# Four residual graph networks on one core: the turn between batch pairs reordered, and the lift's split product packed from three passes into two

## The chip, the cores and the metric

One NeuronCore of a Trainium2 chip runs the kernel. The metric is device time in microseconds, from the start to the end of one execution; lower is better.

## The reference

Eight graphs of 1024 nodes with 64 features each, and a dense 1024 x 1024 adjacency for every graph, go through four small graph networks one after the other. Each network's output is added to its input and normalized over the features. Cut to what is computed:

```
x = layernorm(x + tanh([x, A x] W1 + b1) W2 + b2)         # network 0
x = layernorm(x + A (x W) + b)                            # network 1
h = x W_embed                                             # network 2: three layers
for i in 0, 1, 2:  h = relu(A (h Wl[i] + bl[i]))
x = layernorm(x + (h W_proj + b_proj) * mask)
h = x                                                     # network 3: three layers
for i in 0, 1, 2:  h = relu(A (h W_i + b_i))
x = layernorm(x + (h W_out + b_out) * mask)
```

All is float32. The products with the adjacency A are most of the work: eight per graph.

## The kernel before

**Batches and stages.** The eight graphs are taken in four pairs (`PAIRS`); `s` is 0 or 1 inside a pair, `u` the pair. A graph goes through eight aggregations `k` = 0 to 7, each one product with its adjacency. TensorE's order is `ORDER`: aggregation k of batch 0, then k of batch 1, then k+1 of batch 0. A `stage` (line 814) is one aggregation of one batch, into which the small dense layers of the batch before it in the order are set at two places, `DENSE_AT` (line 54), counted in matmul steps. So the vector engines have about one aggregation's time to turn one batch's result into the next stationary operand. Stage (k, s) below means aggregation k of batch s.

**Precision by splitting.** float32 operands are split into a rounded high part and a low part of the fast matmul type (fp32r). The adjacency of a batch has 1 MB quarters (`SLOTS`, index j): SyncE loads a quarter into `raw` (line 258), ScalarE rounds it into `a_hi` (line 386), VectorE subtracts for `a_lo` (line 528). There is one `raw` for both batches, so a quarter is loaded for the next batch once TensorE's aggregation 0, which reads `raw` directly in full float32 (line 779), and the split are done with it. An aggregation with 64 features ("narrow", k = 1, 2, 5) has 32 matmuls: two terms for 8 chunks `c` and 2 column halves `h`; the others have 48. Aggregation 0 has 16 steps of two fp32 passes.

**Normalization** (`norm`). VectorE adds the residual (line 593 or 590), ScalarE squares (428), VectorE sums (599), ScalarE takes the root (433), VectorE the reciprocal (610) and the product (613), ScalarE rounds (439) and VectorE subtracts (534) for the next stationary operand `stat`; all of it in two halves of 4 chunks. GpSimd adds the bias to the residual `xn` (332, 353).

**The lift** (k = 2 and 5). The aggregated features are split into `feat_hi` (ScalarE, 407) and `feat_lo` (VectorE, 541) and multiplied by the lifting weights in three passes of 512 columns for each half (`feature_layer`, 699; `split_terms`, 703): high by high, low features by high weights, high features by low weights. Rows 0 to 63 of the aggregated result belong to the stationary operand's high part, rows 64 to 127 to its low part.

**The turn** is what lies around the change from pair u to pair u+1. SyncE's queue there is: all quarters of batch 0 of the next pair, the inputs, all quarters of batch 1 of the next pair (`load_raw(1, u + 1)`, line 306), then the store of batch 0 (307), mask and features, the store of batch 1. Both results leave from one buffer, `spare`; before the second is written there, VectorE waits for the first store (line 605), and what is queued behind that wait on VectorE is the centering of the next x, the first quarter of `a_lo` and the normalization `norm(0, 0, u + 1)`. ScalarE's queue in the turn (lines 501 to 515): the last norm, `take_messages` (396), one quarter of `a_hi`, the tanh table, tanh (456), the sqrt table, one quarter, `norm(0, 0)`, `take_messages` of batch 1, the tanh table again, two quarters, then tanh of batch 1 and the sqrt table (load_table is line 423). After tanh comes the product with W2 on TensorE (734).

**At the start** SyncE loads x, the first adjacency, weights, and the second adjacency in that order, and VectorE makes the difference weights for the lifts (643 to 655) before it centers W2.

Of the kernel before, what the change touches and what calls it, by code (L numbers as in the profile page):

```python
# [53 lines left out]
DENSE_AT |= {(0, 0): (4, 6), (0, 1): (5, 11), (7, 1): (6, 6), (1, 0): (5, 16), (1, 1): (5, 16)}  # L54
# [13 lines left out]
def graph_networks(nc: bass.Bass, x, x_feat, adj_t, mask, weights, whole, biases, out):  # L68
    with ExitStack() as ctx:
# [16 lines left out]
        feat_lo = sb("feat_lo", [P, N], F32R)  # L86
# [13 lines left out]
        w_lo = sb("w_lo", [P, N_LIFT], F32R)  # L100
# [5 lines left out]
        eps = sb("eps", [P, 1])  # L106
# [47 lines left out]
        feat_lo_ready = sem("feat_lo_ready")  # L154
        msg_biased = sems("msg_biased", 2)
# [10 lines left out]
        ln_std = sems("ln_std", 2)  # L166
        ln_rstd = sems("ln_rstd", 2)
# [14 lines left out]
        def n_residual(k, u):  # L182
            return u * 4 + (LN_OF[k] + 1)

# [61 lines left out]
        def _(sp):  # L246
# [42 lines left out]
            sp.dma_start(stage_w[:, 0:N_STAGE], weights).then_inc(w_loaded, 16)  # L289
# [6 lines left out]
            load_x_features(1, 0)  # L296
# [3 lines left out]
            def pair(u, more):  # L300
                if more:
                    load_raw(0, u + 1)
                    for s in range(2):
                        load_x(s, u + 1)
                    load_x_features(0, u + 1)
                    load_raw(1, u + 1)
                store(0, u)
                if more:
                    load_mask(0, u + 1)
                    load_x_features(1, u + 1)  # L310
                store(1, u)
                if more:
                    load_mask(1, u + 1)
# [7 lines left out]
        def _(pool):  # L321
# [12 lines left out]
            def take_batch(s, u):  # L334

                residual0(s, u)

            def residual(s, u, k):

                if k > 0:  # L340
# [16 lines left out]
            take_batch(0, 0)  # L357
            take_batch(1, 0)
            pool.wait_ge(w_centered, 4)
# [14 lines left out]
        def _(act):  # L374
# [23 lines left out]
            def fill(k, s, u):  # L398

                for h in range(2):  # L400
# [6 lines left out]
                    nc.scalar.activation(feat_hi[:, cols(h)], agg[s][:, cols(h)], ACT.Copy).then_inc(feat_hi_ready, 1)  # L407

# [7 lines left out]
            def n_table(back, s, u):  # L416

                return u * 4 + (2 * s + back + 1)

            def load_table(fn, loads):  # L420

                act.wait_ge(table_loaded, loads)
                nc.scalar.activation(idle[:], eps[:], fn).then_inc(table_loaded, 1)  # L423

            def square(k, s, u, h):

                act.wait_ge(y_done[s], n_node(k, h, u))
                nc.scalar.activation(sq(s, h), y(s, h), ACT.Square).then_inc(ln_squared[s], 1)  # L428

            def root(k, s, u, h):  # L430

                act.wait_ge(ln_sqsum[s], n_node(k, h, u))
                nc.scalar.activation(ln_d[s][:, chunks(h)], ln_q[s][:, chunks(h)], ACT.Sqrt, bias=eps[:, 0:1],
                                     scale=1.0 / D).then_inc(ln_std[s], 1)
# [6 lines left out]
            def norm(k, s, u):  # L441
# [3 lines left out]
                for h in range(2):  # L445
                    root(k, s, u, h)
# [4 lines left out]
            def tanh(s, u):  # L451
                if s == 0:

                    load_table(ACT.Tanh, n_table(0, s, u))
# [4 lines left out]
            def finish(k, s, u):  # L459

                if k == 0:
                    tanh(s, u)
                    load_table(ACT.Sqrt, n_table(1, s, u))
                elif k in LIFT_OF:
# [12 lines left out]
            nc.scalar.activation(idle[:], eps[:], ACT.Tanh).then_inc(table_loaded, 1)  # L477
# [5 lines left out]
            split_adj(1, 0, None, range(1, 3))  # L483
            load_table(ACT.Sqrt, n_table(1, 0, 0))
            norm(0, 0, 0)
            split_adj(1, 0, None, range(3, SLOTS))
            take_messages(1, 0)
            load_table(ACT.Tanh, n_table(0, 1, 0))
# [33 lines left out]
        def _(dve):  # L522
# [14 lines left out]
            def fill(k, s, u):  # L537

                for h in range(2):
                    dve.wait_ge(feat_hi_ready, n_fill(k, s, h, u))  # L540
                    nc.vector.tensor_tensor(feat_lo[:, cols(h)], agg[s][:, cols(h)],
                                            feat_hi[:, cols(h)].bitcast(F32), ALU.subtract).then_inc(feat_lo_ready, 1)
# [52 lines left out]
            def scale(k, s, u):  # L595
# [12 lines left out]
                for h in range(2):  # L608
                    dve.wait_ge(ln_std[s], n_node(k, h, u))
# [25 lines left out]
            nc.vector.memset(eps[:], EPS).then_inc(eps_set, 1)  # L635
# [4 lines left out]
            split_adj(0, 0, range(SLOTS - 1))  # L640
# [5 lines left out]
            split_adj(0, 0, range(SLOTS - 1, SLOTS))  # L646
            dve.wait_ge(w_product, 1)
            dve.wait_ge(bias_loaded, 16)
# [6 lines left out]
            nc.vector.tensor_tensor(w_lo[:], diff_w[:], w_hi[:].bitcast(F32), ALU.subtract).then_inc(w_ready, 1)  # L655
            dve.wait_ge(whole_loaded, 16)
            center_columns(w_whole, WHOLE_COL["w2"], 1, 1)
            dve.wait_ge(bias_loaded, 16)
            center_columns(bias, BCOL["w2"], 1, 2)
            split_adj(1, 0, range(0, 1))  # L660
            dve.wait_ge(x_loaded[1], 16)
            center_x(1, 0)
            split_adj(1, 0, range(1, 2))
            norm(0, 0, 0)
            split_adj(1, 0, range(2, SLOTS))
# [5 lines left out]
            def pair(u, more):  # L671
                norm(0, 1, u)
                for k, s in ORDER[2:-2]:
# [7 lines left out]
                if more:  # L681
# [3 lines left out]
                    split_adj(1, u + 1, range(1, SLOTS))  # L685
# [6 lines left out]
        def _(pe):  # L692
# [10 lines left out]
            def split_terms(name):  # L703
                return [(w(w_hi, name), feat_hi), (w(w_hi, name), feat_lo), (w(w_lo, name), feat_hi)]
# [33 lines left out]
            def first_dense(k, s, u):  # L738
# [7 lines left out]
                for h in range(2):  # L746
                    if k in LIFT_OF:
                        pe.wait_ge(feat_lo_ready, n_fill(k, s, h, u))
                        feature_layer(den[s], split_terms(LIFT_W[k]), h).then_inc(lift_done[s], 1)
# [7 lines left out]
            def second_dense(k, s, u):  # L757

                if k == 0:
                    pe.wait_ge(w_ready, 1)  # L760
# [25 lines left out]
            def aggregate(k, s, u, start, stop):  # L786
# [9 lines left out]
                steps = [(c, i, h) for h in range(2) for c in range(CH) for i in range(len(terms))]  # L796
                for n, (c, i, h) in list(enumerate(steps))[start:stop]:
                    if n == 0 or (c == HC and i == 0 and h == 0):

                        pe.wait_ge(stat_ready[s], n_stat(k, c // HC, u))  # L800
                    if k == 1 and c % 2 == 0 and i == 0 and h == 0:

                        pe.wait_ge(a_lo_ready[c // 2], batch(s, u) + 1)
# [10 lines left out]
            def stage(k, s, u, k0, s0, u0):  # L814
# [8 lines left out]
            aggregate(0, 0, 0, 0, None)  # L823

# [4 lines left out]
                             start=True, stop=True).then_inc(w_product, 1)  # L829
            pe.wait_ge(ones_set, 4)  # L830

            def pair(u, more):
                for (k0, s0), (k, s) in zip(ORDER, ORDER[1:]):
                    stage(k, s, u, k0, s0, u)
                if more:
                    stage(0, 0, u + 1, 7, 1, u)
                else:
# [55 lines left out]
```

## Time and profile before

| | us |
|---|---|
| median of 3 runs | 781.79 (780.88 to 783.54) |
| profiled execution, its own time | 785.1 |
| its span, first to last instruction | 783.3 |
| TensorE busy in the span | 740.0 (94%) |
| VectorE, ScalarE, GpSimd busy | 302.1, 280.2, 67.2 |

The span cut into 40 slices shows where TensorE is not full, its granted clock in tenths, and the load of the DMA engines:

```profile
PE   5899999999969999999996999999997899999996
PEclk9799999999989999999998999999999899999999
DMA  9920000000643000000066100000006000000000
```

A slice is 19.6 us. Slices 0 and 1 are the start, and the dips near slices 11, 21 and 30 are the three turns. Busy time counts a matmul also where the clock is at half, and overlapping entries once.

### The profile page before, as it was taken

How to read it: one execution, taken by the hardware profiler on the slowest of the kernel's cores; microseconds unless marked ns; L12 is line 12 of the kernel's file. 1: busy time of each engine (PE TensorE's matmuls, PEld its weight loads, DVE VectorE, ACT ScalarE, POOL GpSimd, SP SyncE). 2: the span in 40 equal slices, each digit the busy share in tenths (PEclk: the TensorE clock that was granted, in tenths of full speed). 3: DMA queues.
4: the chain of work that ended last, by engine and by line, in shares of the span. 5: the costliest groups of instructions: out<-in, count | busy, mean ns of one | idle time of the engine just before them, and what ended most of it. 6: DMA issues, size and time to landing. Idle time of an engine off the chain costs nothing.

```text
span 783.3 us, 9396 instructions
## 1 busy us (share of the span) xinstructions
PE 740.0 (94%) x3716; PEld 583.8 (75%) x3716; DVE 302.1 (39%) x559; ACT 280.2 (36%) x473; POOL 67.2 (9%) x56
## 2 busy tenths in 40 slices
PE   5899999999969999999996999999997899999996
PEld 1388888888438888888834888888872588888885
DVE  6734214314474223232538331333263633224213
ACT  5733213314564222222456331223255732223211
POOL 0121001000032000100003300100001220010000
PEclk9799999999989999999998999999999899999999
DMA  9920000000643000000066100000006000000000
GB/s 357 342 100 0 1 1 1 1 0 1 224 168 122 1 0 1 1 1 1 0 229 234 49 1 1 0 1 1 1 8 247 1 0 1 1 1 1 0 1 28
DMA packets 10103, 41.65 MB, mean 53 GB/s; under 512 B 2384, under 2 KB 2512, under 8 KB 5968
## 3 DMA queue, kind: packets, MB, share of 16 engines
q1 hardware_dynamic: 10064, 41.06, 14.5%
q8 instruction: 33, 0.54, 0.3%
q14 instruction: 6, 0.05, 0.0%
HBM read 38.96 MB, written 2.10 MB: 52 GB/s over the span
## 4 chain that ended last, share of the span: by engine, by line
PE 86%; DMA 5%; ACT 4%; DVE 3%; issue 1%; SPq 0%; DVEq 0%; ACTq 0%
PE agg L806 66%; PE den L711 9%; PE agg L711 4%; DMA out<-spare 3%; PE agg L779 3%; PE den L699 3%; ACT a_hi L386 2%; DMA raw<-adj_t 2%; DVE a_lo L528 1%; ACT L423 1%; PE agg L734 1%; PE den L724 1%; DVE ln_q L599 0%; ACT work L456 0%; DVE spare L613 0%
## 5 line engine op out<-in xcount | busy, mean ns | idle before, releaser
L806 PE MATMUL agg<-a_hi,stat 128*128 128x512 f32 x1152 | 373.3, 395 | 18.5 <-DVE stat L534 18.5
L806 PEld LDWEIGHTS agg<-a_hi,stat 128*128 128x128 f32 x1152 | 216.4, 189 | 65.4 <-issue 15.0
L806 PE MATMUL agg<-a_lo,stat 128*128 128x512 f32 x640 | 253.2, 396 | 0.0
L806 PEld LDWEIGHTS agg<-a_lo,stat 128*128 128x128 f32 x640 | 121.6, 190 | 31.0 <-issue 5.8
L413 ACT ACTIVATE work<-agg 128x512 f32<-128x512 f32 x80 | 47.2, 594 | 195.9 <-PE agg L806 195.9
L806 PE MATMUL agg<-a_hi,xstat 128*128 128x512 f32 x256 | 101.0, 394 | 0.0
L806 PE MATMUL agg<-a_lo,xstat 128*128 128x512 f32 x256 | 100.2, 391 | 0.0
L528 DVE TENSOR_TENSOR a_lo<-raw,a_hi 128x2048 fp32r<-128x2048 f32 x32 | 72.1, 2287 | 41.4 <-ACT a_hi L386 41.4
L474 ACT ACTIVATE stat<-work 128x512 fp32r<-128x512 f32 x64 | 40.5, 633 | 121.2 <-DVE work L551 121.2
L711 PEld LDWEIGHTS den<-w_whole,work 128*128 128x128 f32 x640 | 77.4, 191 | 5.3 <-ACT work L413 2.4
L711 PE MATMUL den<-w_whole,work 128*128 128x64 f32 (+1 forms) x640 | 76.9, 273 | 0.0
L779 PE MATMUL agg<-raw,x_in 128*64 128x512 f32 x256 | 64.2, 646 | 10.0 <-DMA raw<-adj_t 9.8
L551 DVE TENSOR_TENSOR work<-den,bias 128x512 f32<-128x512 f32 x32 | 22.2, 692 | 129.4 <-PE den L711 129.4
L386 ACT ACTIVATE a_hi<-raw 128x2048 fp32r<-128x2048 f32 x32 | 59.6, 1905 | 8.2 <-DMA raw<-adj_t 8.1
L551 DVE TENSOR_TENSOR work<-agg,bias 128x512 f32<-128x512 f32 x32 | 22.2, 692 | 98.4 <-PE agg L711 98.4
L428 ACT ACTIVATE work<-work 128x256 f32<-128x256 f32 x64 | 24.7, 417 | 95.6 <-DVE work L590 55.1
L806 PEld LDWEIGHTS agg<-a_hi,xstat 128*128 128x128 f32 x256 | 48.1, 188 | 9.8
L806 PEld LDWEIGHTS agg<-a_lo,xstat 128*128 128x128 f32 x256 | 48.1, 188 | 9.7
L779 PEld LDWEIGHTS agg<-raw,x_in 128*64 128x64 f32 x256 | 18.5, 147 | 46.4 <-issue 38.2
L564 DVE TENSOR_TENSOR work<-den,mk 128x256 f32<-128x256 f32 x32 | 13.3, 423 | 93.8 <-PE den L711 93.8
L353 POOL TENSOR_TENSOR xn<-xn,spare 128x512 f32<-128x512 f32 x16 | 20.7, 1292 | 316.8 <-DVE xstat L534 316.8
L534 DVE TENSOR_TENSOR stat<-work,stat 128x512 fp32r<-128x512 f32 x64 | 44.0, 687 | 3.3
(58 smaller groups left out, 454.0 us busy)
## 6 DMA issues: line engine op xcount, KB each, us to landing
raw<-adj_t SPq DMA_DIRECT2D x32, 1024.0 KB, 6.0
x_in<-x SPq DMA_DIRECT2D x8, 256.0 KB, 7.0
node_in<-x_feat SPq DMA_DIRECT2D x16, 128.0 KB, 5.5
out<-spare SPq DMA_DIRECT2D x8, 256.0 KB, 2.5
w_whole<-whole SPq DMA_DIRECT2D x1, 352.0 KB, 9.3
bias<-biases SPq DMA_DIRECT2D x1, 352.0 KB, 10.2
work<-weights SPq DMA_DIRECT2D x1, 320.0 KB, 11.3
mk<-mask SPq DMA_DIRECT2D x8, 4.0 KB, 1.6
```

The lines of the kernel that those rows point to most:

```text
L353: nc.gpsimd.tensor_tensor(xn[s][:], xn[s][:], term, ALU.add).then_inc(xb_ready[s], 1)
L386: nc.scalar.activation(a_hi[s][:, 2 * j:2 * j + 2], raw[:, 2 * j:2 * j + 2], ACT.Copy).then_inc(a_hi_ready[j], 1)
L413: nc.scalar.activation(work[s][:, cols(h)], agg[s][:, cols(h)], ACT.Copy if k == 1 else ACT.Relu).then_inc(work_ready[s], 1)
L428: nc.scalar.activation(sq(s, h), y(s, h), ACT.Square).then_inc(ln_squared[s], 1)
L474: nc.scalar.activation(stat_hi(s, k + 1, h), node_form(work[s], h), ACT.Copy).then_inc(stat_hi_ready[s], 1)
L528: nc.vector.tensor_tensor(a_lo[s][:, 2 * j:2 * j + 2], raw[:, 2 * j:2 * j + 2], a_hi[s][:, 2 * j:2 * j + 2].bitcast(F32), ALU.subtract).th ...
L534: nc.vector.tensor_tensor(stat_lo(s, k, h), source, stat_hi(s, k, h).bitcast(F32), ALU.subtract).then_inc(stat_ready[s], 1)
L551: nc.vector.tensor_tensor(node_form(work[s], h), node_form(source, h), b_all, ALU.add).then_inc(msg_biased[s], 1)
L699: ins = nc.tensor.matmul(target[:, cols(h)], wt, src[:, cols(h)], start=(start and i == 0), stop=(stop and i == len(terms) - 1))
L711: ins = nc.tensor.matmul(target[:, out_at:out_at + width], work[s][:, c * P:(c + 1) * P], w_whole[:, at:at + width], start=True, stop=True)
L779: ins = nc.tensor.matmul(agg[s][rows(h), 0:HALF], x_in[s][:, c, :], raw[:, c, cols(h)], start=(c == 0), stop=(c == CH - 1))
L806: ins = nc.tensor.matmul(agg[s][:, cols(h)], stationary[:, c, at], src[s][:, c, cols(h)], start=(c == 0 and i == 0), stop=(c == CH - 1 and ...
```

## The change

**SyncE.** The store of batch 0 goes ahead of the loads of batch 1's adjacency, and the store of batch 1 ahead of its last quarter. At the start the staging weights go behind two quarters of the second adjacency.

**Roots of k = 0 on GpSimd.** ScalarE's square is scaled by D^-0.5; GpSimd adds eps and raises to the power -0.5, as four operations of 128 x 4 for a batch. VectorE's reciprocal and ScalarE's root are left out for k = 0. With that ScalarE loads a table twice a pair, not four times: sqrt after `norm(0, 1)`, tanh after `norm(7, 1)`.

**Splits by need.** On ScalarE the first quarter of batch 1 is rounded ahead of `take_messages(0)`, the second after tanh(0), the third after `take_messages(1)` and the fourth after tanh(1). VectorE makes the second `a_lo` quarter before, and the last two after `norm(0, 1)`. Stage (1, 1) on TensorE runs all its `a_hi` matmuls ahead of its `a_lo` matmuls. W2 of stage (0, 1) comes at step 12 in place of 11.

**Lifts.** `feat_mix` has the low part of rows 0 to 63 in its lower half, and a copy of `feat_hi`'s rows 0 to 63 in its upper half, made by ScalarE; `w_mix` is built to match. A lift is then two passes for each half. Its two layers move from steps 6 and 22 to 8 and 15.

**Start.** VectorE's weight preparation and the small weight products on TensorE go behind the first dense layers of batch 0.

```diff
-DENSE_AT |= {(0, 0): (4, 6), (0, 1): (5, 11), (7, 1): (6, 6), (1, 0): (5, 16), (1, 1): (5, 16)}
+DENSE_AT |= {(0, 0): (4, 6), (0, 1): (5, 12), (7, 1): (6, 6), (1, 0): (5, 16), (1, 1): (5, 16)}
+DENSE_AT |= {(k, s): (8, 15) for k in (2, 5) for s in range(2)}
...
-            sp.dma_start(stage_w[:, 0:N_STAGE], weights).then_inc(w_loaded, 16)
...
-            load_raw(1, 0)
+            load_raw(1, 0, range(0, 2))
+            sp.dma_start(stage_w[:, 0:N_STAGE], weights).then_inc(w_loaded, 16)
+            load_raw(1, 0, range(2, SLOTS))
+            load_x_features(1, 0)
...
-                    load_raw(1, u + 1)
                 store(0, u)
                 if more:
+                    load_raw(1, u + 1, range(0, SLOTS - 1))
+                store(1, u)
+                if more:
+                    load_raw(1, u + 1, range(SLOTS - 1, SLOTS))
                     load_mask(0, u + 1)
                     load_x_features(1, u + 1)
-                store(1, u)
-                if more:
                     load_mask(1, u + 1)
...
+            def root(s, u):
+
+                for h in range(2):
+                    pool.wait_ge(ln_sqsum[s], n_node(0, h, u))
+                    nc.gpsimd.tensor_tensor(ln_d[s][:, chunks(h)], ln_q[s][:, chunks(h)], eps[:, 0:1].to_broadcast([P, HC]),
+                                            ALU.add).then_inc(ln_shifted[s], 1)
+                for h in range(2):
+                    pool.wait_ge(ln_shifted[s], n_half(h, u))
+                    nc.gpsimd.tensor_tensor(ln_d[s][:, chunks(h)], ln_d[s][:, chunks(h)], eps[:, 1:2].to_broadcast([P, HC]),
+                                            ALU.pow).then_inc(ln_rstd[s], 1)
...
             def pair(u, more):
-                for k in (0, 1, 4):
+                residual(0, u, 0)
+                root(1, u)
+                residual(1, u, 0)
+                for k in (1, 4):
                     for s in range(2):
                         residual(s, u, k)
                 if more:
                     for s in range(2):
-                        take_batch(s, u + 1)
+                        residual0(s, u + 1)
+                    root(0, u + 1)
...
                     nc.scalar.activation(feat_hi[:, cols(h)], agg[s][:, cols(h)], ACT.Copy).then_inc(feat_hi_ready, 1)
+                for h in range(2):
+                    act.wait_ge(feat_hi_ready, n_fill(k, s, h, u))
+                    nc.scalar.activation(feat_mix[rows(1), cols(h)], feat_hi[rows(0), cols(h)].bitcast(F32), ACT.Copy).then_inc(feat_copied, 1)
...
             def pair(u, more):
-                finish(0, 1, u)
+                tanh(1, u)
+                split_adj(1, u, None, range(3, SLOTS))
                 norm(0, 1, u)
+                load_table(ACT.Sqrt, n_table(0, u))
...
                 if more:
+                    load_table(ACT.Tanh, n_table(1, u))
+                    split_adj(1, u + 1, u, range(0, 1))
                     take_messages(0, u + 1)
-                    split_adj(1, u + 1, u, range(0, 1))
 
                     act.wait_ge(ln_scaled[0], n_node(7, 1, u))
-                    finish(0, 0, u + 1)
+                    tanh(0, u + 1)
                     split_adj(1, u + 1, u, range(1, 2))
                     norm(0, 0, u + 1)
                     take_messages(1, u + 1)
-                    load_table(ACT.Tanh, n_table(0, 1, u + 1))
-                    split_adj(1, u + 1, u, range(2, SLOTS))
-
+                    split_adj(1, u + 1, u, range(2, 3))
...
             def pair(u, more):
+                split_adj(1, u, range(1, 2))
                 norm(0, 1, u)
+                split_adj(1, u, range(2, SLOTS))
...
                     norm(0, 0, u + 1)
-                    split_adj(1, u + 1, range(1, SLOTS))
...
-                return [(w(w_hi, name), feat_hi), (w(w_hi, name), feat_lo), (w(w_lo, name), feat_hi)]
+                return [(w(w_hi, name), feat_hi), (w(w_mix, name), feat_mix)]
...
-                steps = [(c, i, h) for h in range(2) for c in range(CH) for i in range(len(terms))]
+                if (k, s) == (1, 1):
+                    steps = [(c, i, h) for i in range(len(terms)) for c in range(CH) for h in range(2)]
+                else:
+                    steps = [(c, i, h) for h in range(2) for c in range(CH) for i in range(len(terms))]
```

## Rows read from the trace of the kernel before

**Rows 1.** Windows: us, busy us of each engine, granted clock, DMA share, GB/s.
```profile
6.00:47.00 41.00, 34.47 (x143) 16.20 (x144) 29.45 (x43) 28.13 (x35) 4.73 (x5) 0.88 0.90 343
47.00:199.00 152.00, 152.00 (x774) 129.12 (x772) 51.48 (x92) 44.44 (x78) 8.99 (x8) 1.00 0.00 1
199.00:239.00 40.00, 32.06 (x157) 16.43 (x157) 22.93 (x45) 25.61 (x42) 8.33 (x4) 0.91 0.66 232
...
583.00:623.00 40.00, 30.89 (x157) 15.90 (x156) 23.37 (x46) 25.35 (x42) 7.88 (x4) 0.91 0.36 125
```

**Rows 2.** Chain that ended last, first turn: start us, us, what.
```profile
203.75 4.49 PE agg L779 x20
...
209.43 8.04 DMA out<-spare
...
219.71 2.29 DVE a_lo L528
```

**Rows 3.** Timeline, first turn: start, us, engine, line, operation, idle before.
```profile
200.44 0.73 DVE L613 TENSOR_TENSOR spare<-work,ln_d 128x256 f32<-128x256 f32 x2
...
201.14 7.99 SPq L258 DMA_DIRECT2D raw<-adj_t  x4
...
205.48 0.63 ACT L433 ACTIVATE ln_d<-ln_q,eps 128x4 f32<-128x4 f32 x2 [0.15 <-DVE ln_q L599]
208.22 1.21 ACT L396 ACTIVATE node_in<-agg 64x512 f32<-64x512 f32 x2 [2.11 <-PE agg L779]
...
209.46 1.91 ACT L386 ACTIVATE a_hi<-raw 128x2048 fp32r<-128x2048 f32 x1
209.74 1.03 PE L724 MATMUL den<-node_in,w_whole 128*64 128x512 f32 x4
...
211.38 1.28 ACT L423 ACT_TABLE_LOAD   x1
...
212.91 0.69 ACT L456 ACTIVATE work<-den,bias 128x512 f32<-128x512 f32 x1
...
213.65 1.11 PE L734 MATMUL agg<-w_whole,work 64*128 64x64 f32 x16 [1.92 <-ACT work L456]
```

**Rows 4.** Timeline, first turn, the norm's chain and what follows it.
```profile
221.91 0.75 DVE L593 TENSOR_TENSOR work<-agg,xn 128x256 f32<-128x256 f32 x2
...
222.81 0.75 DVE L599 TENSOR_REDUCE ln_q<-work 128x4 f32<-128x256 f32 x2
...
224.45 0.75 ACT L439 ACTIVATE stat<-xn 128x256 fp32r<-128x256 f32 x2 [0.56 <-DVE xn L613]
...
225.45 0.79 PE L806 MATMUL agg<-a_hi,stat 128*128 128x512 f32 x1 [4.56 <-DVE stat L534]
...
232.28 1.11 PE L734 MATMUL agg<-w_whole,work 64*128 64x64 f32 x16 [1.46 <-ACT work L456]
```

**Rows 5.** Operations of the GpSimd line 332: duration ns min, median, max.
```profile
L332 POOL TENSOR_TENSOR xn<-xn,bias x8: 1087/1092/3072, 20.1 to 604.3; 128x512 f32<-128x512 f32 x8
```

**Rows 6.** GpSimd's groups by form: count, busy us, mean ns.
```profile
L324 POOL MEMSET xstat<- 128x8 f32 x2 | 0.2, 113 | 0.3 <-POOLq L887 0.3
```

**Rows 7.** Timeline around the first lift.
```profile
64.73 0.60 ACT L407 ACTIVATE feat_hi<-agg 128x512 fp32r<-128x512 f32 x1 [2.77 <-PE agg L806]
...
65.89 0.40 PE L699 MATMUL den<-feat_hi,w_hi 128*128 128x512 f32 x1
...
67.28 0.39 PE L806 MATMUL agg<-a_hi,xstat 128*128 128x512 f32 x1
```

**Rows 8.** Chain that ended last, an aggregation of 48 steps.
```profile
105.10 10.90 PE agg L806 x48
```

**Rows 9.** Timeline of the start.
```profile
19.32 2.79 PE L779 MATMUL agg<-raw,x_in 128*64 128x512 f32 x8 [2.84 <-DMA raw<-adj_t]
...
40.19 1.36 PE L734 MATMUL agg<-w_whole,work 64*128 64x64 f32 x16
```

**Rows 10.** The page's DMA issues: KB each, median us to landing.
```profile
out<-spare SPq DMA_DIRECT2D x8, 256.0 KB, 2.5
```

More of the change, by code:

```diff
@@ L356, in _ @@
                 set_ones(s)
-            take_batch(0, 0)
-            take_batch(1, 0)
-            pool.wait_ge(w_centered, 4)
+            nc.gpsimd.memset(eps[:, 1:2], -0.5).then_inc(power_set, 1)
+            pool.wait_ge(power_set, 1)
+            pool.wait_ge(eps_set, 1)
+            residual0(0, 0)
+            root(0, 0)
+            residual0(1, 0)
             def pair(u, more):
-                for k in (0, 1, 4):
+                residual(0, u, 0)
+                root(1, u)
+                residual(1, u, 0)
+                for k in (1, 4):
                     for s in range(2):
@@ L444, in norm @@
                     square(k, s, u, h)
-                for h in range(2):
-                    root(k, s, u, h)
+                if k > 0:
+                    for h in range(2):
+                        root(k, s, u, h)
                 if k < 7:
@@ L459, in finish @@
             def finish(k, s, u):
[L461 to L464, printed above, removed]
+                if k in LIFT_OF:
                     fill(k, s, u)
@@ L607, in scale @@
                         dve.wait_ge(xb_ready[r], n_residual(7, u))
-                for h in range(2):
-                    dve.wait_ge(ln_std[s], n_node(k, h, u))
+                for h in range(2) if k > 0 else ():
+                    dve.wait_ge(ln_std[s], n_std(k, h, u))
                     nc.vector.reciprocal(ln_d[s][:, chunks(h)], ln_d[s][:, chunks(h)]).then_inc(ln_rstd[s], 1)
@@ L633, in finish @@
                     norm(k, s, u)
-            nc.vector.memset(eps[:], EPS).then_inc(eps_set, 1)
+            nc.vector.memset(eps[:, 0:1], EPS).then_inc(eps_set, 1)
             nc.vector.memset(ln_q[0][:], 0.0).then_inc(y_masked, 3)
@@ L639, in _ @@
             center_x(0, 0)
-            split_adj(0, 0, range(SLOTS - 1))
+            split_adj(0, 0)
+            dve.wait_ge(whole_loaded, 16)
+            center_columns(w_whole, WHOLE_COL["w2"], 1, 1)
+            dve.wait_ge(bias_loaded, 16)
+            center_columns(bias, BCOL["w2"], 1, 2)
+            split_adj(1, 0, range(0, 1))
             dve.wait_ge(w_loaded, 16)
@@ L645, in _ @@
                                         stage_w[:, at + LAST:at + D], None, ALU.subtract).then_inc(w_diff, 1)
-            split_adj(0, 0, range(SLOTS - 1, SLOTS))
+            norm(0, 0, 0)
             dve.wait_ge(w_product, 1)
-            dve.wait_ge(bias_loaded, 16)
             nc.vector.scalar_tensor_tensor(out=diff_w[:], in0=stage_w[:, LIFT_BIAS:LIFT_BIAS + N_LIFT],
@@ L654, in _ @@
             dve.wait_ge(w_rounded, 1)
[L655 to L661, printed above, removed]
+            nc.vector.tensor_tensor(w_mix[rows(1), :], diff_w[rows(1), :], w_hi[rows(1), :].bitcast(F32), ALU.subtract)
+            nc.vector.tensor_copy(w_mix[rows(0), :], diff_w[rows(0), :]).then_inc(w_ready, 1)
             center_x(1, 0)
-            split_adj(1, 0, range(1, 2))
-            norm(0, 0, 0)
-            split_adj(1, 0, range(2, SLOTS))
             dve.wait_ge(whole_rest_loaded, 16)
@@ L823, in _ @@
             aggregate(0, 0, 0, 0, None)
+            first, second = DENSE_AT[0, 0]
+            aggregate(0, 1, 0, 0, first)
+            first_dense(0, 0, 0)
+            aggregate(0, 1, 0, first, second)
+            second_dense(0, 0, 0)
             pe.wait_ge(w_loaded, 16)
@@ L829, in _ @@
                              start=True, stop=True).then_inc(w_product, 1)
+            aggregate(0, 1, 0, second, None)
             pe.wait_ge(ones_set, 4)
             def pair(u, more):
-                for (k0, s0), (k, s) in zip(ORDER, ORDER[1:]):
+                for (k0, s0), (k, s) in zip(ORDER[1:], ORDER[2:]):
                     stage(k, s, u, k0, s0, u)
@@ L836, in pair @@
                     stage(0, 0, u + 1, 7, 1, u)
+                    stage(0, 1, u + 1, 0, 0, u + 1)
                 else:
@@ L872 @@
     last = np.zeros(P, np.float32)
-    last[LAST] = 1.0
+    last[[LAST, P - 1]] = 1.0
     down = [np.tile(a["L0_gnn_b1"], 2), last]
```

54 lines of the change are left out of this document (29 added, 25 removed).

## The prediction

> **What bounds the kernel now.** I read the windows first. Between the turns TensorE is the bound: from 47 to 199 us it is busy without a gap at full clock, and so between the later turns [rows 1]. The 40 us around each turn hold the loss: in the first TensorE is idle 40 - 32.1 = 7.9 us, and the clock's mean of 0.91 means 7.2 us at its lower level (1.2 of 2.4 GHz), worth another 3.6 us: 11.5 in all, and 12.7 for the third turn [rows 1]. The start (6 to 47 us) loses 6.5 us idle and, at 0.88, 4.9 us by the clock [rows 1]. Filling these holes can bring 3 x 12 + 11 = 47 us at most, and what leaves TensorE's own work comes on top.
>
> Second, the chain in the first turn. Behind the last aggregation on raw data (203.75 + 4.49 = 208.2 us) it goes to a store, issued at 209.43 and landed 8.04 us later, then to VectorE's work queued behind it, with a quarter of a_lo at 219.71 [rows 2]. The result was in the buffer at 201.2, while SyncE first issued four raw loads, until 209.1 [rows 3]; a store's median landing is 2.5 us [rows 10]. So the store waited 8 us to be issued and 5.5 us behind 4 MB of loads.
>
> Third, the timeline. ScalarE has batch 0's messages ready at 209.43, but then rounds a quarter (1.91) and loads the tanh table (1.28 and a dummy operation), so tanh starts at 212.91 and W2 at 213.65, TensorE idle 1.92 [rows 3]. norm(0, 0) starts only at 221.91, and TensorE waits 4.56 us for it [rows 4]. W2 of batch 1 starts at 232.28, 1.46 late, by the same ScalarE order [rows 4].
>
> **The lifts.** An aggregation's matmul takes 10.90/48 = 0.227 us [rows 8]; the six of a lift take 67.28 - 65.89 = 1.39, 0.232 each [rows 7]. There are 2 lifts x 8 graphs = 16, and each loses two matmuls: 32 x 0.232 = **7.4 us**, all on TensorE's path. ScalarE gains two copies of about 0.6 us a lift (the nearest row is feat_hi's, 0.60 [rows 7]); cover is what they need. The second high part ends at 65.33, so the copies end at 65.96 and 66.6. TensorE's step 0 of the next aggregation is 6 x 0.227 before 65.89, at 64.53; step 8 is at 66.35 for the first half (needs the first copy) and 66.81 for the second: 0.2 us of slack. At the old step 6 it would be late. The work behind, relu of two halves from about 67.0 to 68.3, is in time for step 15, at 66.35 + 0.92 + 7 x 0.227 = 68.9. So no stall; if copies took 0.9 us, 0.4 a lift or 6 us would come back.
>
> **The turn, for the first one.** Step by step, with TensorE's own work unchanged.
> - Store 0 is issued at about 201.2 in front of the loads; the first raw load goes from 201.14 to about 201.6 and its transfer starts one store (0.26 MB, 0.7 us) later. VectorE's wait at 206 is over (201.2 + 2.5, with contention 5). So the store leaves the path, and centering is done by 208.9.
> - ScalarE: roots end at 206.1 [rows 3]; the tanh table is loaded by 207.7, in the idle 2.11 us before the messages [rows 3]. But then the first quarter is rounded, 207.7 to 209.6, so the messages begin 1.4 us later than 208.22. They end at 210.8, the pre layer at 211.3, tanh at 212.05, and W2 starts at **212.2**, 1.5 us earlier only.
> - TensorE does the other ten steps of stage (0, 1), 10 x 0.43 (4.49/10 with its last matmul's end [rows 2]): 213.3 to 217.6 if its raw quarters are there. The fourth quarter was issued at 208.8 and landed before the store that was queued behind it, at 217.47 [rows 2]; I put it at 216.6, now behind store 1, while step 12 wants it at 215.9. I count 0.7 us: 218.3.
> - norm(0, 0) goes beside this. From the first y to the first stationary half took 225.4 - 221.9 = 3.5 us [rows 4]. Now y starts at 213.3, and ScalarE's second quarter (212.1 to 214.0) delays the squares by 0.2. The roots: before, from the sum's end (223.57) to both reciprocals (224.1) it was 0.53 us [rows 4]. In its place stand four GpSimd operations on 4 elements, two deep. No row shows one; the bounds are a memset of 8 elements, 0.11 us [rows 6], and 512 elements in 1.09, or 3.07 where VectorE's a_lo runs beside it [rows 5]. I take 0.15 to 0.2 each with 0.15 for every semaphore, as 4 elements are near the memset: 0.7 us more than before, never less, since two engine changes remain. Stat is there at 217.7, before 218.3: no stall. At 1.09 an operation it would come 2.7 us late.
> - Stage (1, 0): five steps to 219.4; batch 1's messages on ScalarE 218.4 to 219.6, the third quarter to 221.5, tanh to 222.2, W2 at **222.3** against 232.28 [rows 4]: **10.0** earlier. Seven steps between (1.6 us) and the pre layer (1.0) cover all but 0.3 of it.
> - norm(0, 1): W2 ends at 223.4, twenty steps are left (4.5), so TensorE is at stage (1, 1) at 227.9, and stat, 3.5 + 0.7 + 0.1 after 223.4, at 227.7. No stall, by 0.2 us. a_lo of quarters 3 and 4 (2.29 each [rows 2]) comes after the norm, until 232.3; the a_hi-first order of stage (1, 1) asks for it from 233, so it is covered.
> - A new stall: the sqrt table (1.28 + 0.2) now stands after norm(0, 1), so ScalarE is free at 229.1, and copies the first half of aggregation (1, 0) until 229.7. The first dense layer is due after five steps, at 229.1: 0.6 us lost, every turn.
>
> Old end of stage (1, 0): 232.28 + 1.04 + 21 x 0.227 = 238.1 (one step more is left there). New: 227.9, with the new stall 228.5. **9.6 us a turn, 28.8 for three**, of the 12 us that are there; the second turn, whose clock was a bit lower, may give a little more.
>
> As a sentence apart: the Trainium skill (ScalarE: Activation LUTs, Rules for kernel authors) budgets about 2.7 us for a switch to another set; the rows here have 1.28 [rows 3]. By the page each of the two loads that leave the path in a turn would be worth 1.4 us more; by the trace it is 1.28, and the trace decides.
>
> **The start.** Batch 1's first quarter set TensorE free at 19.32 [rows 9]. 320 KB of weights go behind it: at about 0.4 MB/us 0.8 us, so 18.5. Stage (0, 1) then runs to about 30.1 as before, since the small weight products (0.8 us) moved into it. norm(0, 0) runs beside it and is ready at 29; before, it came at 32.7, behind VectorE's and ScalarE's quarters. Messages 31.5, third quarter, tanh 34.1, W2 at 34.2 against 40.19 [rows 9]. norm(0, 1) comes 0.6 us late, because VectorE still centers columns and makes a quarter of a_lo, and the table costs 1.2 us: stage (1, 1)'s point is 39.8 + 0.6 + 1.2 = 41.6 against 46.2. **4.6 us**; between 2 and 7 by how these small waits fall. At the end of the program nothing changes: the last pair has no loads in front of its stores.
>
> **Sum.** 7.4 + 28.8 + 4.6 = 40.8 us of the profiled execution's 785.1: 744.3. That execution is 3.3 above the median 781.79; the saving is the same, so **741.0 us**.
>
> **Rivals.**
> - *Cover complete*: quarters come in time, tables fall in gaps. 1 us a turn and 2 us at the start more, lifts as they are: about 734. For it: windows show 12 us a turn to gain. Chance 0.13.
> - *The loads become the turn's bound*: stores share the 16 engines, whose share is already about 1 there; every quarter comes 2 us later than I say, TensorE waits 2 us more a turn and at the start: 741 + 8 = 749. Chance 0.14.
> - *Square or copy pulls a table in*: Square stands now behind tanh's table, which no row shows. If it needs another, 3 loads of 1.28 [rows 3] come back a turn and at the start: 4 x 3.8 = 15 us, 756. The trace has no load at Square or Copy behind sqrt's. Chance 0.05.
> - *GpSimd's roots are medium slow*, 0.5 to 0.7 us each: 1.3 us late on 8 norms (2 a turn, 2 at the start): 751. Chance 0.1.
> - *GpSimd's first power waits once*: a first use on GpSimd waits for its code in the first root; by the longest row of GpSimd, 3.07 [rows 5], less 1.2 us of cover, 2 us once: 743. Chance 0.05. The Trainium skill (GPSIMD Engine Reference, Instruction dispatch) gives the first call of a freshly loaded kernel about 6 us; by that, an estimate from the page, some 746. No row here shows it.
> - *Slower than before*: the power itself is slow. The chain has 0.5 us of cover, so at the blocked row's 3.07 us for each of four operations [rows 5] a norm is 4 x 3.07 - 0.53 - 0.5 = 11.2 late, 8 norms 90 us, against 41 saved: 831. It decides from 1.6 us an operation. Against it: 4 elements where those had 512. Chance 0.02.
> - *The change doesn't do what it says*: the store stays behind something (SyncE waits at a raw quarter's semaphore before it). Lifts and tables only, about 765. Chance 0.01: result 0 is ready at 201.2 when nothing but later loads stand in the queue.
>
> **How the numbers follow.** The forecast has 0.5: 741, itself 736 to 746. The range runs from the complete cover to the slow table case, 731 to 757. All but the slow power and the do-nothing case are faster by far more than 0.3%, about what a measurement can tell from no change: faster 0.96, same 0.01, slower 0.03.
>
> **What would show it.** The store of batch 0 issued before the raw loads and landed within 5 us; no wait of VectorE for it; TensorE's windows around a turn busy for all but 2 to 3 us, clock near 1.0; W2 of both batches waiting under 0.5 us for tanh; a wait of the first dense layer of (1, 0) for ScalarE's copy behind the sqrt table; 32 matmuls at 699 less and none of them waiting for the copy; GpSimd's small operations under 0.3 us. A GpSimd operation over 0.5 us, a table load at Square, or a wait for raw over 1 us a turn would make the prediction wrong.

## The result and the profile after

| | us | ratio to before |
|---|---|---|
| before, median (780.88 to 783.54) | 781.85 | |
| changed, median of 4 (768.58 to 773.45) | 772.11 | 0.9864 (0.9833 to 0.9896) |
| changed, profiled execution | 773.45, span 770.7 | |
| predicted | 741.0 (731 to 757) | |

The kernel is 9.7 us faster by the medians, 10.6 by the ratio of all runs, where 40.8 were forecast. The page's slices show that two of the three turns still have a hole, and that the third has hardly any:

```profile
PE   5989999999959999999995999999999899999997
...
PEclk9999999999979999999998999999999999999999
DMA  9650000000734000000063400000007000000000
```

Slices 11 and 21 hold the first and the second turn. Windows of 40 us around the first and the third (columns as in [rows 1]; here of TensorE alone, so us, busy, clock, DMA share, GB/s):

```profile
190.00:230.00 40.00, 30.22 (x133) 0.87 0.50 180
570.00:610.00 40.00, 38.11 (x195) 1.00 0.36 125
```

The first turn is no better than before (32.1 us busy at 0.91 [rows 1]): 9.8 us idle at 0.87. The third has 1.9 us idle at full clock. Both run the same stages in the same order. TensorE's waits, in us in total, times, longest:

```profile
PE agg L803 <- DMA raw<-adj_t: 15.4, 6, 6.2
PE agg L833 <- issue: 14.0, 4, 6.3
PE den L733 <- ACT work L441: 2.6, 4, 0.8
PE agg L833 <- DVE stat L559: 2.3, 1, 2.3
```

Line 833 is the aggregation (806 before), 803 the one on raw data, 733 the dense layer. The second line is new: 14 us in which TensorE waited for no semaphore that the profile shows. Where it lies, in the timeline of the first turn:

```profile
196.39 0.38 SPq L291 DMA_DIRECT2D out<-spare  x1
...
202.57 0.36 SPq L291 DMA_DIRECT2D out<-spare  x1
...
207.47 1.11 PE L756 MATMUL agg<-w_whole,work 64*128 64x64 f32 x16
...
210.06 0.53 POOL L347 TENSOR_TENSOR ln_d<-ln_q,eps 128x4 f32<-128x4 f32 x2 [5.64 <-DVE ln_q L624]
...
210.54 2.00 POOL L351 TENSOR_TENSOR ln_d<-ln_d,eps 128x4 f32<-128x4 f32 x2
...
212.91 0.99 DVE L559 TENSOR_TENSOR stat<-xn,stat 128x256 fp32r<-128x256 f32 x2
...
213.50 1.94 PE L803 MATMUL agg<-raw,x_in 128*64 128x512 f32 x8 [1.43 <-DMA raw<-adj_t]
...
221.76 0.79 PE L833 MATMUL agg<-a_hi,stat 128*128 128x512 f32 x1 [6.32 <-issue]
...
224.83 0.79 PE L833 MATMUL agg<-a_lo,stat 128*128 128x512 f32 x1 [1.43 <-issue]
...
230.49 1.11 PE L756 MATMUL agg<-w_whole,work 64*128 64x64 f32 x16
```

The stores leave when they should, and norm(0, 0) is done at 213.9, before the last raw matmuls end at 215.44. All that stage (1, 0) needs is there, and TensorE starts at 221.76. It is the place at which the changed loop jumps back. TensorE's sequencer at the line of its loop, in the changed kernel (durations in ns: min, median, max):

```profile
L874 PEldq COMPARE_BRANCH  x3: 83/3938/7832, 213.6 to 599.3; - x3
```

and in the kernel before:

```profile
L840 PEldq COMPARE_BRANCH  x3: 83/3837/3863, 203.8 to 588.3; - x3
```

The third entry, 83 ns, is the loop's end, where nothing jumps. The two that jump back take 3.84 and 3.86 us before, 7.83 and 3.94 after. Before, the jump came at 203.8, when 4.49 us of raw matmuls were still to run [rows 2]. In the changed kernel it comes at 213.6, with 1.9 us of matmuls left. The jump that begins at 213.6 and takes 7.83 us ends at 221.4, and TensorE goes on at 221.76. So the suspicion falls on where the loop's boundary stands in the order of work. The change moved it from behind stage (0, 0) to behind stage (0, 1), in lines of TensorE's program that the diff under "The change" leaves out:

```diff
             def pair(u, more):
-                for (k0, s0), (k, s) in zip(ORDER, ORDER[1:]):
+                for (k0, s0), (k, s) in zip(ORDER[1:], ORDER[2:]):
                     stage(k, s, u, k0, s0, u)
                 if more:
                     stage(0, 0, u + 1, 7, 1, u)
+                    stage(0, 1, u + 1, 0, 0, u + 1)
```

The prediction never spoke of it.

The second surprise is the power on GpSimd, groups by form of the changed kernel (count, busy us, mean ns):

```profile
L351 POOL TENSOR_TENSOR ln_d<-ln_d,eps 128x4 f32<-128x4 f32 x16 | 16.0, 1012 | 0.0
...
L347 POOL TENSOR_TENSOR ln_d<-ln_q,eps 128x4 f32<-128x4 f32 x16 | 3.2, 201 | 61.0 <-DVE ln_q L624 59.9
```

### The profile page after: what moved, and what is told of

Read it like the earlier page. It is cut to its first block, busy times and chain, and to the rows that moved or that the text cites. A ratio compares the mean times of both kernels' runs of the same rounds, so it can differ in the third digit from the quotient of the medians.

```text
span 770.7 us, 9423 instructions
## 1 busy us (share of the span) xinstructions
PE 730.0 (95%) x3684; PEld 573.9 (74%) x3684; DVE 306.8 (40%) x544; ACT 281.3 (37%) x472; POOL 95.2 (12%) x89
## 4 chain that ended last, share of the span: by engine, by line
PE 78%; issue 8%; DVE 5%; POOL 3%; DMA 3%; ACT 2%; POOLq 0%; ACTq 0%; DVEq 0%; SPq 0%
PE agg L833 61%; PE den L733 8%; PE agg L733 4%; DMA raw<-adj_t 3%; DVE a_lo L553 2%; PE den L721 2%; PE agg L803 2%; POOL ln_d L351 2%; POOL xn L371 1%; ACT a_hi L411 1%; ACT L451 1%; POOL xn L341 1%; DVE ln_q L624 0%; PE agg L756 0%; DVE xn L638 0%
## 5 line engine op out<-in xcount | busy, mean ns | idle before, releaser
L833 PE MATMUL agg<-a_hi,stat 128*128 128x512 f32 x1152 | 362.5, 395 | 11.3 <-issue 8.7
L833 PE MATMUL agg<-a_lo,stat 128*128 128x512 f32 x640 | 241.9, 393 | 5.3 <-issue 5.3
L553 DVE TENSOR_TENSOR a_lo<-raw,a_hi 128x2048 fp32r<-128x2048 f32 x32 | 76.7, 2429 | 38.5 <-ACT a_hi L411 38.3
```

Source lines behind the costliest of these rows:

```text
L553: nc.vector.tensor_tensor(a_lo[s][:, 2 * j:2 * j + 2], raw[:, 2 * j:2 * j + 2], a_hi[s][:, 2 * j:2 * j + 2].bitcast(F32), ALU.subtract).th ...
L833: ins = nc.tensor.matmul(agg[s][:, cols(h)], stationary[:, c, at], src[s][:, c, cols(h)], start=(c == 0 and i == 0), stop=(c == CH - 1 and ...
```

## The experiments

Three theories stood at first. **A**: TensorE's jump back is exposed. **B**: the raw loads collide with the stores in the turn. **C**: the slow power holds the norms. Ratios are to the kernel before, run beside each.

**1. The changed kernel with TensorE's loop written out.**

```diff
-            with pe.Fori(0, PAIRS - 1) as u:
-                pair(u, True)
-            pair(PAIRS - 1, False)
+            for u in range(PAIRS):
+                pair(u, u < PAIRS - 1)
```

> The changed kernel with TensorE's loop over pairs written out (no jump back), nothing else changed. Theory A (the jump back is the loss: TensorE's sequencer has nothing queued while the loop's first instructions come in, in turns 1 and 2 of the changed kernel): both turns look like its third, which had no jump; from stage (1, 0) to W2 they took 8.7 and 9.9 us against 4.3, after idle times of 6.3 and 2.4, so 10.7 + 8.0 = 19 us less: about 753 us, ratio to before 0.963. Theory B (the raw loads collide in the turn): the idle time stays, 772 us. Theory C (GpSimd's power of 1.0 us an operation holds the norm): no change, 772.

Measured: 752.44 us, ratio 0.9612 (0.9572 to 0.9653). The waits and the first turn:

```profile
PE agg L803 <- DMA raw<-adj_t: 12.7, 5, 6.4
PE den L733 <- ACT work L441: 2.3, 3, 0.8
PE agg L833 <- DVE stat L559: 2.2, 1, 2.2
```

```profile
190.00:230.00 40.00, 38.62 (x202) 1.00 0.53 185
```

The 14 us of "issue" are gone, the clock stays at its upper level, and 19.7 us are gained, against 19 that were worked out for theory A. B and C, each expecting no change, fall as causes of this part.

**2. The changed kernel with the jump back at its old place**, between stages (0, 0) and (0, 1).

```diff
-                    stage(0, 1, u + 1, 0, 0, u + 1)
...
-            with pe.Fori(0, PAIRS - 1) as u:
-                pair(u, True)
+            pair(0, True)
+            with pe.Fori(1, PAIRS - 1) as u:
+                stage(0, 1, u, 0, 0, u)
+                pair(u, True)
+            stage(0, 1, PAIRS - 1, 0, 0, PAIRS - 1)
```

> The changed kernel with TensorE's jump put back to where it was, between stages (0, 0) and (0, 1) of the next pair; one jump is left in the second turn, and the loop's end in the third. Theory A: the jump is made while the matmuls of stage (0, 0) are still queued (4.5 us of them), a jump took 3.9 us in the kernel before, so it is hidden: about 753 to 756 us. Theory B or C: 772.

Measured: 757.68 us, ratio 0.9655 (0.9629 to 0.9681). The one jump that is left took 4.81 us, at 385.9, and was not covered whole; two idle times follow it:

```profile
390.95 1.94 PE L803 MATMUL agg<-raw,x_in 128*64 128x512 f32 x8 [0.71 <-issue]
...
397.08 0.89 PE L756 MATMUL agg<-w_whole,work 64*128 64x64 f32 x13 [2.01 <-issue]
```

Theory A holds. But the old place is only just enough, and the idle time comes in two pieces here, as at 221.76 and 224.83 above.

**3 and 4. The kernel before, its loop written out, and its jump moved alone.** The second has `stage(0, 1, 0, 0, 0, 0)` ahead of the loop and the changed kernel's `pair`.

> The kernel before with TensorE's loop written out. Theory A: its two jumps lay under 4.5 us of queued matmuls and cost nothing, so 781 to 782 us, no change. If a jump costs wherever it stands, some 8 us less: 774.

> The kernel before with only its jump moved to where the changed kernel has it, behind stage (0, 1). Theory A: the jump now comes in at 218 us, where only 2 us of matmuls are queued and TensorE waits for the norm until 225.4 in any case; 3.9 to 7.8 us fit into that wait nearly whole, so 781 to 786 us. Theory B or C: no change, 782.

Measured: 781.68 us, ratio 0.9982 (0.9966 to 0.9998), and 782.78 us, ratio 0.9987 (0.9964 to 1.001). The first interval just leaves out 1: at most 2.7 us may hang on the jumps, not the 8 of their whole length. In the kernel before the jump is covered at either place: at the old one by queued matmuls, at the new one by TensorE's wait for the norm, which a jump of this length fits into (the longest wait for stat is 6.2 us):

```profile
L843 PEldq COMPARE_BRANCH  x3: 79/3536/3693, 215.2 to 598.9; - x3
...
PE agg L806 <- DVE stat L534: 17.8, 4, 6.2
```

So the jump's cost was no property of its place alone. It became visible when the change removed the wait that had hidden it.

**5. The kernel before with the lifts' part alone.**

```diff
-                return [(w(w_hi, name), feat_hi), (w(w_hi, name), feat_lo), (w(w_lo, name), feat_hi)]
+                return [(w(w_hi, name), feat_hi), (w(w_mix, name), feat_mix)]
```

and what belongs to it: the copies, `w_mix`, the wait for them, and steps 8 and 15.

> The kernel before with the lifts' part alone: two packed passes, steps 8 and 15. By the sum of the prediction 32 matmuls of 0.232 us less and nothing back: 7.4 us, 774.5. If the copies on ScalarE come too late for step 8 (slack 0.2 us) or take cover from other work, 0.25 us or more of 16 lifts come back: 778 or more.

Measured: 776.21 us, ratio 0.9904 (0.9886 to 0.9921), of 781.85 that is 7.5 us less (6.2 to 8.9). This term stands.

**6. Written out, the power replaced by a multiplication** (ALU.pow to ALU.mult, line 352).

> The changed kernel with TensorE's loop written out, and the power on GpSimd replaced by a multiplication, so the norms of k = 0 are computed wrongly; it shows what the power's 1.01 us an operation costs. If the power was the mis-sized term of the norm's chain (2.0 us for two where some 0.4 were counted), TensorE loses its 2.2 us wait at the start and about 1 us of waits in each turn at stages (1, 1): about 747 us against 752.4. If the turn is held by the raw loads and tables alone: 752.

Measured: 745.41 us, ratio 0.9509 (0.949 to 0.9528), against 0.9612 in experiment 1: 1.03% or 8.1 us for the power, more than the 5 expected. Its operation and TensorE's waits:

```profile
L351 POOL TENSOR_TENSOR ln_d<-ln_d,eps 128x4 f32<-128x4 f32 x16 | 3.0, 211 | 0.2 <-issue 0.2
```

```profile
PE agg L803 <- DMA raw<-adj_t: 11.0, 5, 6.2
PE den L733 <- ACT work L441: 0.3, 1, 0.3
```

The wait of 2.2 us for stat at the start is gone, and of those for ScalarE's copy only 0.3 us is left.

**7. Written out, both stores behind the raw loads again.**

```diff
-                store(0, u)
-                if more:
-                    load_raw(1, u + 1, range(0, SLOTS - 1))
-                store(1, u)
-                if more:
-                    load_raw(1, u + 1, range(SLOTS - 1, SLOTS))
+                    load_raw(1, u + 1)
+                store(0, u)
...
+                store(1, u)
```

> The changed kernel with TensorE's loop written out, and SyncE's order in the turn as it was before: both stores behind the raw loads of batch 1. If the store's wait is what freed the turn, VectorE waits 8 to 9 us for it again, the a_lo quarter and norm(0, 0) start at +16 us, and three turns lose 5 to 6 us each: 768 to 771. If that wait is hidden by the new orders on ScalarE and VectorE: 752 to 754.

Measured: 778.16 us, ratio 0.9937 (0.9913 to 0.9961), 3.25% or 25 us above experiment 1, 8 a turn. VectorE's wait of the kernel before is back, 32.6 us in three turns, and TensorE's for the norm:

```profile
DVE ln_d L634 <- DMA out<-spare: 32.6, 3, 11.2
```

```profile
PE agg L832 <- DVE stat L558: 24.5, 4, 7.9
```

So the turn's gain hangs on the stores' place. While VectorE stands behind the store, the other parts of the change add nothing: the whole is then 0.63% or 4.9 us under the kernel before, where the lifts alone gave 7.5 (the intervals just overlap), and TensorE's waits for stat are 24.5 us where the kernel before has 18.5:

```profile
PE agg L806 <- DVE stat L534: 18.5, 4, 6.1
```

Which of the other parts makes these waits longer was not tested; the power is among them.

**8. Written out, the sqrt table behind the copies of aggregation (1, 0).**

```diff
-                load_table(ACT.Sqrt, n_table(0, u))
                 for k, s in ORDER[2:-2]:
                     finish(k, s, u)
+                    if (k, s) == (1, 0):
+                        load_table(ACT.Sqrt, n_table(0, u))
```

> The changed kernel with TensorE's loop written out, and the sqrt table loaded behind the copies of aggregation (1, 0) in place of ahead of them. TensorE waits 0.6 to 0.8 us for those copies in each of four pairs; if the table makes that wait, it goes: about 749.5 against 752.4. If the copies are late for the norm in front of them, 752.

Measured: 750.10 us, ratio 0.9557 (0.9535 to 0.9579). In its profile the dense layer's wait for ScalarE's copy of aggregation (1, 0) is gone; the 0.4 us left are a wait for the messages:

```profile
PE agg L834 <- DVE stat L560: 2.2, 1, 2.2
PE den L747 <- ACT node_in L421: 0.4, 1, 0.4
```

The median gains 2.3 us against experiment 1; the ratios' intervals overlap, so the size is not settled, the wait is. Since experiment 6 removed that wait as well, with the table left where it was, it takes both: a late norm and the table behind it.

**9 and 10. In addition one power for both halves; then all five engines' loops written out.**

```diff
...
+                pool.wait_ge(ln_sqsum[s], n_node(0, 1, u))
+                nc.gpsimd.tensor_tensor(ln_d[s][:], ln_q[s][:], eps[:, 0:1].to_broadcast([P, CH]),
+                                        ALU.add).then_inc(ln_shifted[s], 2)
+                pool.wait_ge(ln_shifted[s], n_half(1, u))
+                nc.gpsimd.tensor_tensor(ln_d[s][:], ln_d[s][:], eps[:, 1:2].to_broadcast([P, CH]),
+                                        ALU.pow).then_inc(ln_rstd[s], 2)
```

> The changed kernel with TensorE's loop written out and the table behind the copies (750.1 us, ratio 0.956), and the root on GpSimd as one addition and one power of 128 x 8 for both halves. If the power's 1.01 us is a cost of the operation and not of its 4 elements, the second half's root comes 0.9 us earlier and the first half's 0.4 later: TensorE's waits at (1, 1) shrink by some 0.5 us in four pairs: 748. If it is by element (2 us for 8), the first half's root comes 1.3 us later: 752 to 755.

> The same with the loops of the four other engines written out too. If jumps of ScalarE, VectorE, GpSimd and SyncE also leave work late in the turn, 1 to 4 us less; if their queues run ahead far enough (none of them is the bound there), no change.

Measured: 749.94 us, ratio 0.9584 (0.9546 to 0.9622), and 752.78 us, ratio 0.9614 (0.9584 to 0.9644). The first can't be told from experiment 8. The second's interval overlaps that of experiment 9 and lies just above that of experiment 8 (up to 0.9579), so written out the other four loops gain nothing; a small loss isn't excluded. The power has a part by operation and a part by element:

```profile
L349 POOL TENSOR_TENSOR ln_d<-ln_d,eps 128x8 f32<-128x8 f32 x8 | 13.2, 1645 | 1.1
```

1.645 for 8 elements a partition and 1.012 for 4 make, on a straight line through these two, 0.158 us an element and 0.38 an operation, neither of the two ends that were written down. So one power for both halves saves GpSimd 0.38 us and makes the first half wait for the sums of the second.

**11. The changed kernel, its loop kept, with the multiplication.**

> The changed kernel, TensorE's loop kept, with the power replaced by a multiplication (norms of k = 0 wrong). In turns 1 and 2 TensorE waits for its own instructions until after the norm of stage (1, 0) is ready, so there only the second norm's delay shows; the start and the third turn gain as in the written-out one. 8 us were gained there by ratio; here 5 to 6: 766. If the power were what causes the idle time after the jump, both go together: 747 to 750.

Measured: 763.06 us, ratio 0.9745 (0.9716 to 0.9774): 1.19% or 9.3 us less than the changed kernel, more than the 5 to 6 expected. Most of the jump's loss is still there:

```profile
PE agg L803 <- DMA raw<-adj_t: 13.2, 5, 6.1
PE agg L833 <- issue: 12.1, 4, 4.0
```

The jumps took 4.57 and 4.88 us here, where the first took 7.83 in the changed kernel, and the idle time is 12.1 us in place of 14.0; that is part of the surplus. From here to experiment 6, which differs by the written-out loop alone, it is 0.9745 to 0.9509, 18.5 us, close to the 19.7 of experiment 1. So the jump and the power are separate costs and add up.

**12. The changed kernel with its two jumps in the middle of the body**, between stages (3, 1) and (4, 0).

```diff
...
+            def early(u):
+                for (k0, s0), (k, s) in zip(ORDER[1:7], ORDER[2:8]):
+                    stage(k, s, u, k0, s0, u)
+
+            def late(u, more):
+                for (k0, s0), (k, s) in zip(ORDER[7:], ORDER[8:]):
...
+            early(0)
             with pe.Fori(0, PAIRS - 1) as u:
-                pair(u, True)
-            pair(PAIRS - 1, False)
+                late(u, True)
+                early(u + 1)
+            late(PAIRS - 1, False)
```

> The changed kernel with TensorE's jump moved between stages (3, 1) and (4, 0), two jumps back as before. Stage (3, 1) has 48 matmuls of 0.227 us and no waits, so TensorE's sequencer runs as far ahead as its queue lets it. If that lead is the some 4 us seen ahead of stage (0, 1) in the kernel before and a jump takes 3.7 to 3.9 us away from the raw loads, it is covered: 752 to 754, as with the loop written out. If the lead in time is shorter, a few us a jump: 756 to 762. If a jump costs its whole time wherever it stands: 768 to 772.

Measured: 756.28 us, ratio 0.9646 (0.9599 to 0.9693), 15.8 us under the changed kernel with the same number of jumps. They took 3.35 us each, at 282.7 and one period later, and TensorE has no gap there:

```profile
L879 PEldq COMPARE_BRANCH  x3: 83/3347/3357, 282.7 to 649.3; - x3
```

```profile
270.00:300.00 30.00, 30.00 (x150) 1.00 0.01 2
...
455.00:485.00 30.00, 30.00 (x155) 1.00 0.01 2
```

So the jumps leave no idle time there, though the median lies in the band that was written down for a lead too short. What this profile has above experiment 1's are waits for raw quarters, 16.5 against 12.7 us in all, the longest new one 2.4 us in the first turn with the clock at 0.96 behind it. Nothing in the edit touches the loads; by the intervals the two kernels may be equal, and where the 3.8 us between the medians come from was not tested.

## Why the prediction was wrong

The forecast was 741.0, and the time is 31.1 above it. The experiments split that: 19.7 us is TensorE's jump (experiment 1) and 8.1 the power (6). With both taken away the ratio of 0.9509 is 743.5 us. The rest, 3.3 us by the medians or 2.5 by the ratio, no run splits further; experiment 6's own runs lie between 741.89 and 746.79.

**The step that failed first** is the turn's "with TensorE's own work unchanged". The rows of matmuls were counted, the loop around them was not: its jump was a term put at nothing. The loop's body is turned by one stage, and the kernel before's trace had the jump's price, 3.84 and 3.86 us on TensorE's sequencer, at a place where it cost nothing. The sum treated TensorE's order as one straight list. In turns 1 and 2 the price was not only 6.3 + 1.4 and 2.4 + 3.9 us idle: the clock fell to its lower level behind them, so from the start of stage (1, 0) to W2 the first turn took 8.7 us, 1.4 of them idle, and the third 4.3. The Trainium skill (Advanced Engine Details and Errata, Control Flow Timing) has about 108 ns for a compare-and-branch; that is near the row of 83 ns where the loop falls through, and the jumps back in these traces, 3.35 to 7.83 us, are far above it.

**The turn's own terms** can be read in experiment 1. From the start of the last raw matmuls of stage (0, 0) to W2 of stage (0, 1):

```profile
199.84 6.23 PE L803 MATMUL agg<-raw,x_in 128*64 128x512 f32 x28
...
208.76 1.11 PE L756 MATMUL agg<-w_whole,work 64*128 64x64 f32 x16
...
219.02 1.11 PE L756 MATMUL agg<-w_whole,work 64*128 64x64 f32 x16
```

That is 19.2 us. Before it was 232.28 - 203.68 = 28.6, and 222.3 - 203.68 = 18.6 was forecast:

```profile
203.68 6.23 PE L779 MATMUL agg<-raw,x_in 128*64 128x512 f32 x28
```

The step "W2 10.0 us earlier" measured 9.4. But the forecast took the first turn three times, and the first is the best one. The third turn of experiment 1 needs 21.4 us (before, 588.13 to 616.75, it was 28.6 too), and 2.24 of them are a wait for a raw quarter:

```profile
564.23 6.23 PE L803 MATMUL agg<-raw,x_in 128*64 128x512 f32 x28
...
579.53 1.94 PE L803 MATMUL agg<-raw,x_in 128*64 128x512 f32 x8 [2.24 <-DMA raw<-adj_t]
...
585.63 1.11 PE L756 MATMUL agg<-w_whole,work 64*128 64x64 f32 x16
```

**The term that was mis-sized** is the root on GpSimd: 0.15 to 0.2 us an operation. The addition took 0.20, the power 1.01. It came nearer to the 1.09 of 512 elements than to the memset, though I had excluded that end by its size. Nor are the four operations "two deep": all four stand in GpSimd's one queue, and VectorE makes the products of both halves ahead of its first subtraction, so the first half also waits for the second half's power. From the first y to the first subtraction for stat it is 4.26 us in experiment 1's first turn (209.92 to 214.18) and 3.03 in experiment 6's (206.12 to 209.15), so the power makes a norm 1.2 us later. The rival "medium slow" had 0.5 to 0.7 us, 10 us and a chance of 0.1; the measured 8.1 is near its price, and 1.2 us near its 1.3 a norm, but with a duration that was too low; that they agree is in part luck.

**The sqrt table's stall** of 0.6 us stood: 2.6 us in four pairs in the changed kernel. But its cause is the table together with a norm that the power made late (experiments 6 and 8).

**The stores** stood, issued at 196.4 ahead of the loads, with no wait of VectorE behind them. Their worth was not worked out by itself; experiment 7 has it at 25 us.

**The lifts** stood: 7.4 forecast, 7.5 measured. The copies took 0.62 us where 0.6 was counted, and no matmul waited for one.

**The start**: 4.6 us were forecast. The dense layer of (1, 0) came at 44.3 against some 47.5, 3.2 us earlier. W2 of batch 1 came as forecast, at 34.12. But VectorE made a quarter of a_lo from 35.26 on (2.28 us), and right behind it, at 37.46, the first y of norm(0, 1), 2.2 us after W2's end where 0.6 were counted; with the power on top TensorE waited 2.3 us for stat. With the multiplication (experiment 6) the same quarter ran from 34.05, y came at 36.25, the wait was gone and the dense layer came at 41.73. So the power had made VectorE's queue late already one norm earlier.

**The rivals.** "Loads become the bound" was in part there: TensorE waited 2.0, 2.6 and 1.8 us for raw quarters in the changed kernel's three turns and 0.3, 1.2 and 2.2 in experiment 1's, where 0.7 were counted. No table load came in at Square. The first power waited for nothing either: all sixteen took 1.006 to 1.022 us, so the page's 6 us for a first call (the Trainium skill, GPSIMD Engine Reference, Instruction dispatch) is not seen in this trace. None of the rivals was the one that decided, and the range did not reach 772.

**The range** was made from the terms in view. A term that was never listed can't widen it.

## What to carry to other kernels

Where a loop's body is rotated or a stage is moved across its boundary, list the jump back as an instruction of its engine, with its duration from the sequencer's rows, and ask what is queued ahead of it at the new place and what hid it at the old one. Put the boundary into a stretch in which the bounding engine has a long run of work without waits; here the middle of the body left no idle time, and writing the loop out removed the jump. When a wait is taken away, look for what had been hiding in it, and price a new operation by its kind: a power is not an addition of as few elements.

## What the runs showed of the hardware

A jump back of TensorE's loop took 3.35 to 3.94 us in nine cases, 4.57 to 4.88 in three and 7.83 in one. The two shortest, 3.35 and 3.36, are those in the middle of the body, with the DMA engines idle (share 0.02); the four long ones all came while raw data was loading (shares 0.58 to 0.97). But jumps of 3.60 to 3.86 us came under loads too (0.76 to 0.82), so loading alone doesn't decide. Why one was double, and why the idle time after a jump comes in two pieces (6.3 and 1.4, or 2.4 and 3.9 us), is open; no run separated them. The jumps lasted long whether TensorE was busy or idle, and only work queued ahead, or a wait that was there anyway, covered them. A power on GpSimd took 1.012 us for 4 elements a partition and 1.645 for 8, a multiplication of 4 elements 0.21.

The best kernels of the study are the changed one with TensorE's loop written out and the table later, at 750.1 us, and the same with one power, at 749.9: 0.956 and 0.958 of the time before, 22 us better than the change as it was made; the two can't be told apart.
